# Two buffers in turn for sums, indices, weights and x1 in a pipelined lookup kernel, in loops of two batches per turn

## The diff under test

Every buffer that was copied to a current set becomes a pair, chosen by the batch's parity p, and all loops take two batches in one turn so that p is known when the program is built. The copies w_cur, idx_cur, x1m, x1Tm and kv_c go, and with them the steps H of VectorE; x1c and x1Tc are now copied straight from x1a and x1Ta of batch i-1. The back uses its batch's own kv buffer as its scratch, as it used kv_c. TensorE starts the back on x1_kept and waits for chunk_saved at its first read of kv; ScalarE waits for the weights (f_weights) before it scales, and GpSimd for the indices alone. In the first turns of VectorE a step of the gather moves (FIRST_DVE). kv_acc and kv_c are replaced by kv0 and kv1, of the same size.

```diff
-FIRST_DVE = "FFFFFFFFFFFFFFFFFFFFFFFFFFFHFFFFFFFFFFGFFFFFGFFFFGFFH"
+FIRST_DVE = "FFFFFFFFFFFFFFFFFFFFFFFFFFFFFFFFFFFFFGFFFFFFGFFFFGFF"
-ORDER_DVE = "BFFFGBGBFFBBBGBBGFBFFFFGFFBFFFGFBFBGFBFBBFFFFFGBBBBGFFBFBGFHFBGFFFGFFFFFFFBGBBFFBFBFGGBFBFFGFFFHB"
+ORDER_DVE = "BFFFGBGBFFBBBGBBGFBFFFFGFFBFFFGFBFBGFBFBBFFFFFGBBBBGFFBFBGFFBGFFFGFFFFFFFBGBBFFBFBFGGBFBFFGFFFB"
...
-        idx_next = sb("idx_next", [P, T, H * K], u32)
-        idx_cur = sb("idx_cur", [P, T, H * K], u32)
-        w_next = sb("w_next", [P, T, H * K])
-        w_cur = sb("w_cur", [P, T, H * K])
-        kv_acc = sb("kv_acc", [P, T, H, ROW])
-        kv_c = sb("kv_c", [P, T, H, ROW])
+        idx = [sb(f"idx{p}", [P, T, H * K], u32) for p in range(2)]
+        wgt = [sb(f"wgt{p}", [P, T, H * K]) for p in range(2)]
+        kv = [sb(f"kv{p}", [P, T, H, ROW]) for p in range(2)]
...
-            with eng.Fori(1, NB - 1) as i:
-                if opening:
-                    opening(i, True)
-                F, B, G, H = front(i + 1), back(i - 1), gather(i), hand(i + 1)
-                take_turns(order, F=F, B=B, G=G, H=H)
-                nothing_left(F, B, G, H)
+            with eng.Fori(1, NB - 1, 2) as i:
+                for u in range(2):
+                    if opening:
+                        opening(i + u, 1 - u, True)
+                    F, B, G = front(i + (u + 1), u), back(i + (u - 1), u), gather(i + u, 1 - u)
+                    take_turns(order, F=F, B=B, G=G)
+                    nothing_left(F, B, G)
...
-            gather_batch(0)
-            with pool.Fori(1, NB) as i:
-                gather_batch(i)
+            gather_batch(0, 0)
+            with pool.Fori(1, NB - 1, 2) as i:
+                for u in range(2):
+                    gather_batch(i + u, 1 - u)
+            gather_batch(NB - 1, 1)
...
-                    act.wait_ge(S["idx_ready"], b * 2 + (t + 1))
+                    act.wait_ge(S["f_weights"], b * 2 + (t + 1))
...
-                if after(b, 0):
-                    act.wait_ge(S["f_qp_ps"], b * 4)
-                if after(b, 0):
-                    act.wait_ge(S["f_mid"], b)
-                copy(x1Ta[:, :], bank[2][:, 0:N]).then_inc(S["f_x1nT"], 1)
+                if after(b, 1):
+                    act.wait_ge(S["x1_kept"], b - 1)
+                copy(x1Ta[p][:, :], bank[2][:, 0:N]).then_inc(S["f_x1nT"], 1)
...
-                pe.wait_ge(S["c_snap"], b + 1)
+                pe.wait_ge(S["x1_kept"], b + 1)
...
+                    if g == 0:
+                        pe.wait_ge(S["chunk_saved"], b * CH + CH)
...
-                    copy(x1c[:, :, :], x1m[:, :, :]).then_inc(S["dve_step"], step())
-                    copy(x1Tc[:, :], x1Tm[:, :]).then_inc(S["dve_step"], step())
-                    dve.wait_ge(S["dve_step"], steps())
-                if isinstance(i, int) and i == NB:
-                    return
-                copy(x1m[:, :, :], x1a[:, :, :]).then_inc(S["dve_step"], step())
-                dve.wait_ge(S["f_x1nT"], i + 1)
-                copy(x1Tm[:, :], x1Ta[:, :]).then_inc(S["f_mid"], 1)
-                dve.wait_ge(S["f_mid"], i + 1)
-
-            def handover(b):
-
-                for t in range(T):
-                    dve.wait_ge(S["f_sim_used"], b * 2 + (t + 1))
-                    dve.wait_ge(S["f_weights"], b * 2 + (t + 1))
-
-                    if not (isinstance(b, int) and b == 0):
-                        dve.wait_ge(S["part_scaled"], b * (PARTS * CH) + ((t + 1) * H * PARTS - PARTS * CH))
-                    copy(w_cur[:, t, :], w_next[:, t, :]).then_inc(S["dve_step"], step())
-                    copy(idx_cur[:, t, :], idx_next[:, t, :]).then_inc(S["idx_ready"], 1)
-                    yield
+                    dve.wait_ge(S["f_x1nT"], i)
+                    copy(x1c[:, :, :], x1a[1 - p][:, :, :]).then_inc(S["dve_step"], step())
+                    dve.wait_ge(S["dve_step"], steps())
+                    copy(x1Tc[:, :], x1Ta[1 - p][:, :]).then_inc(S["x1_kept"], 1)
...
-                    copy(kv_acc[:, t, h, :], bank[j % 2][:, 0:ROW]).then_inc(S["chunk_saved"], 1)
+                    copy(kv[p][:, t, h, :], bank[j % 2][:, 0:ROW]).then_inc(S["chunk_saved"], 1)
...
-                    copy(idx_next[:, t, :], fidx[:, :, :].rearrange("p a b -> p (a b)")).then_inc(S["f_sim_used"], 1)
+                    copy(idx[p][:, t, :], fidx[:, :, :].rearrange("p a b -> p (a b)")).then_inc(S["idx_ready"], 1)
...
-            def back(b):
-                dve.wait_ge(S["chunk_saved"], b * CH + CH)
-                dve.wait_ge(S["dve_step"], steps())
-                copy(kv_c[:, :, :, :], kv_acc[:, :, :, :]).then_inc(S["c_snap"], 1)
+            def back(b, p):
+                sw, sxn, srcp, sfr, xN, vv, E = spent(p)
```

More of the change, by code:

```diff
@@ L19 @@
 FIRST_PE = "FFFFFFFFFFFGGGGGG"
-FIRST_DVE = "FFFFFFFFFFFFFFFFFFFFFFFFFFFHFFFFFFFFFFGFFFFFFGFFFFGFFH"
+FIRST_DVE = "FFFFFFFFFFFFFFFFFFFFFFFFFFFFFFFFFFFFFGFFFFFFGFFFFGFF"
 ORDER_ACT = "GGBBBGBBBFFGFBGBGBFGBFFGBFFGBFGGBFBGBGGBBGGBGFGBGBBGBGFBGGFGBBBGGBGBBGGBBGBGGBBF"
@@ L119, in build_program @@
         xna = sb("xna", [P, T, D])
[L120 to L123, removed]
+        x1a = [sb(f"x1a{p}", [P, T, D]) for p in range(2)]
+        x1Ta = [sb(f"x1Ta{p}", [P, N]) for p in range(2)]
         qp = sb("qp", [P, H, N])
@@ L169, in place, with spent @@
             return buf[:, at:at + n]
-        kv_flat = kv_c[:, :, :, :].rearrange("p t h r -> p (t h r)")
+        kv_flat = [kv[p][:, :, :, :].rearrange("p t h r -> p (t h r)") for p in range(2)]
         oT_flat = oT[:, :, :].rearrange("p h n -> p (h n)")
[L173 to L176, removed]
+        def spent(p):
+            flat = kv_flat[p]
+            sw = place(flat, 0, T * H * G).rearrange("p (t h g) -> p t h g", h=H, g=G)
+            sxn, srcp, sfr, xN = (place(flat, T * H * G + i * DI, DI) for i in range(4))
+            vv = place(flat, T * H * G + 4 * DI, KC * D).rearrange("p (k d) -> p k d", d=D)
+            E = place(flat, T * H * G + 4 * DI + KC * D, H * G).rearrange("p (h g) -> p h g", g=G)
+            return sw, sxn, srcp, sfr, xN, vv, E
+        sxn = spent(1)[1]
         NZ = (2 * KC + 2) * G
@@ L223, in build_program @@
             f_agg_ps=1, f_x1=1, f_x1n=1, f_x1nT_ps=1, f_x1nT=1, f_qp_ps=4, f_qp=4,
-            f_sim_ps=4, f_sim=4, f_sim_used=2, f_fs=2, f_exp=2, f_weights=2, f_mid=1,
+            f_sim_ps=4, f_sim=4, f_fs=2, f_exp=2, f_weights=2, x1_kept=1,
             idx_ready=2, part_scaled=PARTS * CH, part_added=PARTS * CH, chunk_saved=CH,
-            c_snap=1, c_qT_ps=4, c_qT=4, c_kT_ps=4, c_kT=4, c_sim_ps=4, c_sm=4, c_exp=4, c_prob=4,
+            c_qT_ps=4, c_qT=4, c_kT_ps=4, c_kT=4, c_sim_ps=4, c_sm=4, c_exp=4, c_prob=4,
             c_pT_ps=4, c_pT=4, c_oT_ps=4, c_oT=4, c_wo_ps=1, c_x2=1, c_adj=16, c_xn2=1,
@@ L253, in run_batches, with take_turns @@
         def run_batches(eng, first, order, last, setup, front, gather, back,
-                        opening=None, handover=None, closing=None):
-            def take_turns(letters, F=iter(()), B=iter(()), G=iter(()), H=iter(())):
+                        opening=None, closing=None):
+            def take_turns(letters, F=iter(()), B=iter(()), G=iter(())):
                 for letter in letters:
-                    next(dict(F=F, B=B, G=G, H=H)[letter], None)
+                    next(dict(F=F, B=B, G=G)[letter], None)
             def nothing_left(*stages):
@@ L264, in run_batches @@
             END = object()
[L265 to L268, removed]
+            F, G = front(0, 0), gather(0, 0)
+            take_turns(first, F=F, G=G)
+            assert next(F, END) is END, "turns are missing"
             setup()
             if opening:
[L271 to L274, removed]
-            with eng.Fori(1, NB - 1) as i:
-                if opening:
-                    opening(i, True)
-                F, B, G, H = front(i + 1), back(i - 1), gather(i), hand(i + 1)
-                take_turns(order, F=F, B=B, G=G, H=H)
-                nothing_left(F, B, G, H)
+                opening(0, 0, False)
+            F = front(1, 1)
+            take_turns(order.replace("G", "", first.count("G") // 3), F=F, G=G)
+            nothing_left(F, G)
+            with eng.Fori(1, NB - 1, 2) as i:
[5 more added lines that the diff above has]
+                    nothing_left(F, B, G)
             if opening:
-                opening(NB - 1, True)
-            B, G = back(NB - 2), gather(NB - 1)
+                opening(NB - 1, 1, True)
+            B, G = back(NB - 2, 0), gather(NB - 1, 1)
             take_turns(last, B=B, G=G)
@@ L286, in run_batches @@
             if opening:
-                opening(NB, True)
-            for _ in back(NB - 1):
+                opening(NB, 0, True)
+            for _ in back(NB - 1, 1):
                 pass
@@ L417, in _, with gather_batch @@
             assert done == NPOOL, done
-            def gather_batch(b):
+            def gather_batch(b, p):
                 for j in range(CH):
```

(47 more changed lines are left out.)

## What the kernel has to compute

```python
x = x + _L0_gnn_ref(_layernorm(x), adj, nodemask, W, b)       # gives x1
x = x + _L0_ffn_ref(_layernorm(x), Wq_pk, pk_keys, Wq, keys_table, values_table, Wo)
x = x + _L1_gnn_ref(_layernorm(x), adj, theta, W_h, W_t, b_t)
x = x + _L1_ffn_ref(_layernorm(x), ...)

def _L0_ffn_ref(x, Wq_pk, pk_keys, Wq, keys_table, values_table, Wo):   # 8 heads, 16 rows of 128+128
    q = (x @ Wq).reshape(b, n, HEADS, DIM) * DIM ** (-0.5)
    kv_scores, indices = _pk(x, Wq_pk, pk_keys)     # top 16 of 128*128, softmax over them
    ind = indices + offsets[None, None, :, None]
    k = jnp.einsum('bnhk,bnhkd->bnhd', kv_scores, keys_table[ind])
    v = jnp.einsum('bnhk,bnhkd->bnhd', kv_scores, values_table[ind])
    ...                                             # causal attention of q on k and v, times Wo
```

## Where the time went without the edit

| | us |
|---|---|
| time, median of 3 runs | 10689.28 (10684.57 to 10690.36) |
| the profiled execution: its own time | 10689.41 |
| the profiled execution: its span | 10687.6 |
| GpSimd (POOL) busy | 7870.8 (74%) |
| of that the gathers, L434, 8192 of 960 ns mean | 7864.8 |
| idle time of GpSimd before the gathers | 2594.2 |
| TensorE matmul (PE) busy | 7516.3 (70%) |
| VectorE (DVE) busy | 5989.9 (56%) |
| ScalarE (ACT) busy | 4373.8 (41%) |
| the DMA queue of the gathers, share of 16 engines | 35.1% |
| granted clock of TensorE | 0.812 |

### Its profile

One profiled execution on the slowest core, in us unless ns is written; L12 is line 12 of the kernel. 1 busy time (PEld: TensorE's weight loads), 2 busy tenths in 40 slices (PEclk: granted clock), 3 DMA queues, 4 the chain that ended last, 5 costly groups with the idle time before them and its releaser, 6 DMA issues.

```text
span 10687.6 us, 121439 instructions
## 1 busy us (share of the span) xinstructions
PE 7516.3 (70%) x35104; PEld 6138.8 (57%) x35104; DVE 5989.9 (56%) x23278; ACT 4373.8 (41%) x11010; POOL 7870.8 (74%) x8218
## 2 busy tenths in 40 slices
PE   4576777776667767677777777776677776777776
PEld 3465556655556655565655565555565555656554
DVE  5465555565555665555655555655555655556522
ACT  2344444444444444444444444444444444444441
POOL 5777777777777777777777777777777777777771
PEclk7788888888888888888877888878888888888886
DMA  3333333333333333333333333333333333333330
GB/s 102 106 107 105 108 108 106 107 106 106 108 107 107 107 107 106 107 106 107 107 105 107 106 108 107 106 105 108 107 107 107 106 107 107 108 107 104 105 106 22
DMA packets 439225, 1115.85 MB, mean 104 GB/s; under 512 B 139223, under 2 KB 174298, under 8 KB 438491
## 3 DMA queue, kind: packets, MB, share of 16 engines
q0 software_dynamic: 393216, 1074.27, 35.1%
q1 hardware_dynamic: 45274, 32.91, 1.0%
HBM read 1102.45 MB, written 4.19 MB: 104 GB/s over the span
## 4 chain that ended last, share of the span: by engine, by line
POOL 64%; issue 22%; PE 8%; ACT 2%; DVE 2%; DMA 1%; POOLq 0%; ACTq 0%; DVEq 0%
POOL ring L434 64%; PE bank L606 4%; PE wide L606 3%; ACT ring L461 2%; DMA ring<-in_tables,idx_cur 1%; PE wide L728 0%; POOLq L430 0%; ACT att L527 0%; ACT att L525 0%; DVE sim L1086 0%; DVE fidx L1088 0%; ACT att L451 0%; DVE sim L1083 0%; POOLq L431 0%; PE wide L803 0%
## 5 line engine op out<-in xcount | busy, mean ns | idle before, releaser
L434 POOL DMA_INDIRECT ring<-in_tables,idx_cur x8192 | 7864.8, 960 | 2594.2 <-issue 2560.9
L606 PE MATMUL bank<-ring,ident 128*128 128x256 f32 x16384 | 4690.1, 452 | 1544.4 <-ACT ring L461 1543.3
L461 ACT ACTIVATE ring<-ring,w_cur 128x256 f32<-128x256 f32 x8192 | 3375.1, 495 | 4490.1 <-DMA ring<-in_tables,idx_cur 4427.9
L606 PEld LDWEIGHTS bank<-ring,ident 128*128 128x128 f32 x16384 | 3728.4, 232 | 2402.7 <-ACT ring L461 1624.0
L981 DVE COPY kv_acc<-bank 128x256 f32<-128x256 f32 x512 | 215.5, 422 | 1291.4 <-PE bank L606 1275.1
L451 ACT ACTIVATE att<-wide 128x512 f32<-128x512 f32 (+2 forms) x384 | 231.4, 603 | 1056.9 <-PE wide L606 631.8
L1110 DVE TENSOR_TENSOR att<-wide,causal 128x384 f32<-128x384 f32 x256 | 130.9, 553 | 739.1 <-PE wide L606 735.4
L1086 DVE TENSOR_TENSOR sim<-sim,bank 128x800 f32<-128x800 f32 x512 | 505.3, 987 | 17.7
L1088 DVE TENSOR_REDUCE fidx<-sim 128x16 f32<-128x800 f32 x512 | 504.8, 986 | 17.7
L1083 DVE TENSOR_TENSOR sim<-fpf,bank 128x800 f32<-128x800 f32 x512 | 503.1, 983 | 9.1
L728 PE MATMUL wide<-ident,att 128*128 128x128 f32 x768 | 131.1, 317 | 516.4 <-DVE att L1127 516.4
(11 more groups left out here) (250 smaller groups left out, 9096.3 us busy)
## 6 DMA issues: line engine op xcount, KB each, us to landing
ring<-in_tables,idx_cur POOLq DMA_INDIRECT x8192
adja<-in_adj SPq DMA_DIRECT2D x32, 256.0 KB
adjc<-in_adj SPq DMA_DIRECT2D x32, 256.0 KB, 4.2
xa<-in_x SPq DMA_DIRECT2D x32, 128.0 KB
out_x<-res SPq DMA_DIRECT2D x32, 128.0 KB, 2.8
in_s<-in_inT SPq DMA_DIRECT2D x1, 2336.0 KB
fcd_s<-in_fcdT SPq DMA_DIRECT2D x1, 1024.0 KB
hout_s<-in_houtT SPq DMA_DIRECT2D x1, 1024.0 KB
```

The costliest lines, as they stand in the source:

```text
L434: pool.indirect_dma_start(out=ring[:, n % RING, k, :], out_offset=None, in_=tables, in_offset=bass.IndirectOffsetOnAxis(ap=idx_cur[:, t, s ...
L461: last = act.activation(ring[:, n % RING, k, :], ring[:, n % RING, k, :], ACT.Copy, scale=w_cur[:, t, s:s + 1])
L606: return pe.matmul(out_, lhsT, rhs, start=start, stop=stop)
```

## Expected

The prediction took GpSimd to bound the kernel in all but its first and last stretch. It summed 10689.3 - 50 - 4 - 2.3 - 1 = 10632 us, range 10610 to 10655 us.

## Timing with the edit

The kernel now needs 0.5% less time.

| | before | after |
|---|---|---|
| time, median of 6 runs, us | 10689.46 (10684.57 to 10693.79) | 10635.4 (10630.34 to 10638.24) |
| ratio after to before | | 0.995, 95% interval 0.9937 to 0.9962 |
| span of the profiled execution, us | 10687.6 | 10635.9 |
| from the first gather's start to the last one's, us | 10372.2 | 10328.8 |
| from the last gather's start to the end, us | 221.3 | 214.4 |

The kernel became 54.1 us faster. The two profiled executions differ by 51.7 us, and this splits without a rest: 1.4 us before the first gather (94.1 to 92.7), 43.4 us over the gathers, 6.9 us behind them.

The account below looks back on a forecast made before the run.

Parts of the forecast that it names:

- GpSimd bounds the kernel: All but the first and last stretch: gather plus issue, 1.25 us, sets about 320 us a batch; other engines have slack.
- 31 holds of 1.6 us, 50 us: Among the gathers: 31 of 32 copies of the sums to kv_c each hold GpSimd 1.6 us; removing them gives 50 us.
- Short copies, 4 us: Beside the gathers: dropping copies of x1m, x1Tm, weights and indices, 0.2 to 0.4 us each, saves 4 us in all.
- The end behind the last gather, 2.3 us: Last batch's back part: without TensorE's exposed wait for the kv_c copy, the tail is 2.3 us shorter.
- The start, 1 us: Before the first gather: it needs one copy fewer and can start about 1 us earlier.
- The way to the other side: Doubled loop body: instruction supply or a reordered wait costs GpSimd 2.5 us a batch, ending at 10710 us; slower 0.03.

## Review

### Why the prediction came right, and which of its terms missed

**The main cause.** The kernel became 54 us faster because VectorE's copy of 4096 elements per partition, 2.3 us once a batch, is gone. It had held GpSimd, the bounding engine, 31 times for 1.5 to 1.8 us, 51.8 us in all by the trace of before. With that copy put back alone the changed kernel took 10677.0 us beside 10680.6 us of the kernel before, and had 31 gathers over 2 us again. With the same copy on ScalarE it took 10633.3 us and with the copy on VectorE cut into 16 instructions 10635.8 us, both without one such gather. Some 7 of the 54 us came behind the last gather, where TensorE no longer waits for that copy.

**GpSimd bounds the kernel.** This held: before and after it issues its gathers with 0.30 us between them, and of the 47.3 us by which all gathers together became shorter 43.4 us came off the time from the first gather to the last. VectorE's busy time fell by 116 us (5989.9 to 5874.2), but that was not the source: with the copy cut into 16 VectorE has some 3.7 us of work a batch put back, more than the one copy of 2.3 us, and the kernel kept 45 us of the gain.

**31 holds of 1.6 us, 50 us.** Each of the 31 long copies that fall among gathers was to have held one gather for 1.6 us. The mechanism and the size were right: 51.8 us in the trace. In the time of whole runs the copy put back cost 50 us against the level estimated for the changed kernel on that chip (10627 us, from its ratio), and 44 and 41 us against the kernels with the copy on ScalarE and in 16 pieces. These two are no free comparison: the ScalarE copy makes the end 5 us longer, and the 16 pieces hold gathers for 6 us in all. One term beside it stays open: with the copy put back GpSimd waited 1.6 us beyond issue for a free part of the ring (2.4 us where TensorE waited for the copy as well), in the changed kernel 16.1 us, but in the kernel before, held as often, 12.9 us.

The Trainium skill, SBUF — State Buffer, section "Who interferes with whom", says that a VectorE copy in a mode that uses two ports takes a port pair shared with GpSimd for the whole instruction, and whoever comes second is blocked; and that ScalarE waits for nobody. The traces agree: held gathers end 0.12 or 0.81 us after the copy (below), and the ScalarE copy of 3.6 us holds none. A VectorE reciprocal of 3.35 us holds none either, but a VectorE multiplication of two SBUF operands, 1.23 us, holds a gather as the copy does (below). That what is held goes back with each instruction is what the run with 16 copies shows: two or three gathers a batch took 1.03 us, and none beside the copies over 1.07 us.

**Short copies, 4 us.** Dropping the copies of x1, weights and indices was to save 4 us. The traces show nothing of this term. In the kernel before 102 gathers ran beside a dropped short copy and not beside the long one, and together they took 0.4 us over 0.946 us each. The prediction had also misread its row: of the short copies beside the gather at 444.01 us the first two, from 444.17 us, were the ones to x1c and x1Tc, which the change keeps. In whole runs, with the long copy and TensorE's wait for it put back and the short ones still gone, the kernel took 10682.5 us against 10680.6 us of before, a ratio of 1.0 (0.999 to 1.001); that alone would be too coarse to rule out 4 us.

**The end behind the last gather, 2.3 us.** It was to become shorter by TensorE's wait for the last copy. Too small: 6.9 us came. The wait was 2.3 us shorter as forecast (3.31 to 1.01 us), but the 16 q matmuls behind it took 3.81 us where they had taken 6.51 us, another 2.7 us. TensorE had idled 3.35 us ahead of them, now 1.05 us, and the granted clock, which stands at one of two levels, 1.2 or 2.4 GHz, was 0.56 of full speed in the mean of these matmuls before and 1.00 after. The last 1.8 us go with the clock too: some 20 us behind the start of the q matmuls a group of 4 matmuls took 1.12 us before and 0.66 after, and one of 8 took 2.93 us before and 1.58 after, at a granted clock of 0.50 before and 1.00 after. Behind them the two kernels run alike. With the copy put back and TensorE waiting for it ahead of the q matmuls the end was 221.2 us, with the copy put back alone 214.4 us, and the longer end came in the same matmuls (6.49 against 3.81 us, 1.11 against 0.66, 2.93 against 1.58). So it is the wait for the copy, and not the copy, that made the end long. This rests on one trace of each kernel. The prediction gave the wait its own length and nothing for the clock.

**The start, 1 us.** The first gather was to start 1 us earlier, for want of one copy ahead of it; by the trace it was 1.4 us.

**The way to the other side**, loops of twice the length that cost GpSimd 2.5 us a batch, did not come: before and after 0.30 us lie between two gathers at the loops' ends as elsewhere. The misses on the short copies and on the end had opposite signs, and 4 us of idle time between gathers and 4.4 us on the gathers that were not held, which no term had, came on top. That the sum (10632 us) lay within 4 us of the measured 10635.4 us is in that part luck; its large term was not.

### What to carry to other kernels

When GpSimd issues DMAs back to back and sets the time, list its longest instructions and see what VectorE ran beside them: a long copy from SBUF to SBUF is then priced on GpSimd's path, however idle VectorE is. Here the next on that list is VectorE's multiplication of 1024 elements a partition, which after the change still stretches 31 gathers by 19.3 us in all. If such a copy can't be taken away by a second buffer, cut it into pieces of some 0.3 us or give it to ScalarE; here both kept most of the 54 us (45 and 47 us, against the kernel before on the same chip). A wait in front of matmuls in an otherwise serial end can cost more than its length, through the clock: here 2.3 us of it cost 6.8.

### What the runs showed of the hardware

- A gather is held in one of two ways. In all 31 held gathers of the kernel before, and in all 31 of the changed kernel with the copy put back, where the copy began up to 0.43 us after the gather's start the gather ended 0.12 us after the copy, and where the copy had begun before the gather it ended 0.81 or 0.82 us after it. An undisturbed gather takes 0.946 us. A copy that began only 0.01 us after the gather's start let it go on to the later of the two stops.
- The other way round VectorE loses little. Where the copy began 0.53 us into a gather, that gather took 0.95 to 0.96 us and the copy 2.53 us in place of 2.29. So VectorE loses at most 0.25 us, where GpSimd loses 1.5 to 1.9 us in a held gather.
- A VectorE multiplication of two SBUF operands, 128x1024 in fp32, 1.23 us, holds a gather as the copy does: 31 gathers before and 31 after ended 0.81 or 0.82 us after it. A reduction of as many elements (1.22 us) and a reciprocal of 3.35 us left the gathers beside them at 0.95 us.
- Cutting the copy in 16 cost VectorE some 1.4 us a batch (3.7 for 2.3 us) and gave GpSimd 1.5 us a batch back.
- 16 matmuls of 128x256 in fp32 took 3.81 us (238 ns each) after 1.05 us of idling and 6.51 us (407 ns each) after 3.35 us, at a mean granted clock of 1.00 and 0.56.
